# GpSimd's gathers of graph edges wait for their rows to land, and the edge batches are dealt out anew over three stages

## The chip, the cores and the metric

One Trainium2 chip, one core of it. The metric is the device time of the whole kernel in microseconds (us), the median of several runs; lower is better.

## What is computed

Two layers of a graph network over 1250 nodes with 1024 features. Each layer adds to the nodes a graph part, a linear-attention part and an expert part. The change touches the graph part of layer 0 alone, which scores every edge (21250 of them, self loops included):

```python
xl = (x @ Wl).reshape(n, H, D)
xr = (x @ Wr).reshape(n, H, D)
msg = xl[src] + xr[dst]
act = jnp.where(msg > 0, msg, NEG_SLOPE * msg)
e = jnp.einsum('ehd,hd->eh', act, att)
```

with 4 heads of 64. The kernel stores `xl` and `xr` in DRAM as rows of 260 float32 (256 features and four values that stand for the linear share of the activation), and the scores of the edges in a DRAM table with a cell for each pair of nodes. The softmax over each node's edges and the weighted sums come later, from that table.

## The kernel before

The program is a sequence of phases with a barrier behind each: no engine starts the next phase before all have ended the last. Three phases in a row carry the edge work beside work of their own: `count_phase` counts the edges between node tiles (one-hot rows by DVE and ACT, products by TensorE, ten tiles t), `mix_phase` computes q, k, v and the attention sums for eight pairs of heads, `output_phase` the attention's output projection (eight parts k, then four column slabs g of ten tiles). TensorE's matmuls fill the last two.

An edge column is 128 edges, one per partition; a batch b is two columns (`EB`), and there are 84 batches (`BATCHES`). The class `Edges` holds the work:

- `gather(b, j)`: POOL issues two indirect DMAs for column j, rows of `xl` by the source node into `gl` and rows of `xr` by the target node into `gr`, 128 rows of 1040 bytes each. The buffers are a ring of `RING` = 6 batches; a batch may be gathered when DVE has done the batch six before it (semaphore `s_e`). Each gather adds 16 to the semaphore `s_g` of its slot.
- `EdgeTurns.step`: DVE waits until all four gathers of batch u have landed, then does four operations (add, scale, reduce, add) that give the scores. `self.u` counts batches.
- `scatter(b, j)`: POOL waits for DVE's batch (`s_e`, for j = 0 only), then for the column's predecessor to have landed (`s_sc`), and issues one indirect DMA that writes 128 x 4 scores to the table.
- `gpsimd(pool, first, end)`: POOL's program. It gathers the first `AHEAD` = 5 batches, and then for each b from `first` to `end` the batch b + 5, with a scatter of an earlier batch behind each column. `written(b)` says how far the scatters have got: 8 batches behind at first (`LAG`), and from batch `COUNT_BATCHES` on one less with each batch, down to 1. So seven steps there scatter two batches. Ahead of the first scatter, `diagonal` waits for the fill of the table (DMAs from SP) and writes the self loops.

POOL's three shares are `gpsimd(0, 24)`, `gpsimd(24, 72)` and `gpsimd(72, 84)`, so it gathers batches 0 to 28 in the count phase, 29 to 76 in `mix_phase` and 77 to 83 in `output_phase`. DVE's shares are batches 0 to 23 (some at the end of each tile t), 24 to 71 (after the six units of `EDGE_AFTER` in each of the eight pairs of heads) and 72 to 83 (two ahead of part k = 0, one each ahead of k = 1, 4 and 7, then at set tiles of the slabs; 18 places in all, used while batches are left). DVE works in order, so a step that waits holds all of DVE's work behind it, the low parts of the split operands among it, for which TensorE waits.

Of the kernel before, what the change touches and what calls it, by code (L numbers as in the profile page):

```python
# [16 lines left out]
D = 1024  # L17
# [272 lines left out]
HD = HID // HEADS  # L290
# [3 lines left out]
EB = 2  # L294
BATCHES = -(-EDGE_COLS // EB) + 1
ET = EB * BATCHES
RING = 6
AHEAD = 5
LAG = 8
COUNT_BATCHES = 24  # L300
E_N = 8
EARLY = CHUNKS[2][0] // R
DEEP = 3
ROWS = 4
TREE_END = 80
SLAB_BATCHES = 6
MIX_END = COUNT_BATCHES + SLAB_BATCHES * (D // (2 * HD))
PAIRS = EDGES // (2 * R)
KH = HID // P
XW = HD + 2  # L310
# [158 lines left out]
class Edges:  # L469
# [50 lines left out]
    def gather(self, pool, b, j):  # L520
# [3 lines left out]
        for row, (buf, x) in enumerate(((self.gl, self.xl), (self.gr, self.xr))):  # L524
            pool.indirect_dma_start(buf[:, slot, j, :], None, x, self.at(row, EB * b + j)).then_inc(self.s_g[slot], 16)  # L525

    def scatter(self, pool, b, j):
        if j == 0:
            pool.wait_ge(self.s_e, b + 1)
        k = EB * b + j  # L530
        pool.wait_ge(self.s_sc, 16 * (T + 1) + 16 * k)
        pool.indirect_dma_start(self.scores, self.at(2, k), self.e[:, k, :], None).then_inc(self.s_sc, 16)  # L532
# [10 lines left out]
    def written(self, b):  # L543

        return max(0, b + 1 - max(1, LAG - max(0, b - COUNT_BATCHES)))

    def gpsimd(self, pool, first, end):
        if first == 0:
            pool.wait_ge(self.s_cell, 1)
            for b in range(AHEAD):  # L550
                for j in range(EB):
                    self.gather(pool, b, j)
        for b in range(first, end):
            done = range(self.written(b - 1) if b else 0, self.written(b))
            if 0 in done:
                self.diagonal(pool)
            for j in range(EB):
                if b + AHEAD < BATCHES:
                    self.gather(pool, b + AHEAD, j)
                for d in done[:1]:  # L560
                    self.scatter(pool, d, j)
            for d in done[1:]:
                for j in range(EB):
                    self.scatter(pool, d, j)
        if end == BATCHES:
            for d in range(self.written(end - 1), end):
                for j in range(EB):
                    self.scatter(pool, d, j)
            pool.wait_ge(self.s_sc, 16 * (T + 1) + 16 * ET)
# [145 lines left out]
def count_phase(nc, ident, at, deg_inv, heavy, counts, edges):  # L715
    spans, node, local, ends, nil, pm = counts.spans, counts.node, counts.local, counts.ends, counts.nil, counts.pm
    TURN = HOTS_DEEP
    with Phase(nc, "count") as ph:
# [14 lines left out]
        with nc.Block() as block:  # L733
            @block.sync
            def _(sp):
                counts.fill.issue(sp, len(counts.fill.left))
                for t in range(T):
                    sp.wait_ge(s_sb, t + 1)
                    move_rows(sp, at[t], a_tr, s_st)
                sp.wait_ge(s_st, LANDED * T)  # L740

            @block.gpsimd
            def _(pool):
                edges.gpsimd(pool, 0, COUNT_BATCHES)

            @block.vector
            def _(dve):
# [4 lines left out]
                for t in range(T):  # L752
                    lo, num, base = spans(dve, t)
                    with dve.Fori(0, num) as i:
                        for j in range(TURN):
# [3 lines left out]
                                              ALU.is_equal).then_inc(s_hot, 1)  # L759
                    while todo.u < COUNT_BATCHES * (t + 1) // T:  # L760
                        todo.step()
# [558 lines left out]
EDGE_AFTER = (("q", 0), ("kv", 1), ("kv", 4), ("kv", 7), ("q", 1), ("q", 2))  # L1320
# [4 lines left out]
def mix_phase(nc, name, act_hi, act_lo, wq, wk, wv, biases, sum_eps, flip, ident, mixt, output, edges=None):  # L1325
# [8 lines left out]
    flat = [(-1, "w", c) for c in W_ORDER]  # L1334
# [12 lines left out]
    with Phase(nc, name) as ph:  # L1347
# [60 lines left out]
        with nc.Block() as block:  # L1408
# [44 lines left out]
            @block.gpsimd  # L1453
            def _(pool):
                pool.memset(one[:, :], 1.0).then_inc(s_one, 1)
                pool.memset(eps[:, :], 1e-6).then_inc(s_one, 1)
                pool.memset(sums_f[:, :], 0.0).then_inc(s_zero, 1)
                if edges is not None:
                    edges.gpsimd(pool, COUNT_BATCHES, MIX_END)

            @block.vector
            def _(dve):
# [5 lines left out]
                def start(g, kind, j):  # L1468
                    if kind == "kv" and has_y:
                        U = unit(g, kind, j)  # L1470
                        if j == 0:
                            dve.wait_ge(s_bias, 32 * g + 32)
                        dve.wait_ge(s_kv, T * g + j + 1)
                        room(U)
                        dve.tensor_tensor(y[0:R, U % 3, 0:2 * PAIR], bank[bank_of((g, kind, j))][0:R, 0:2 * PAIR],
                                          bias_kv[:, :], ALU.add).then_inc(s_y, 1)
# [39 lines left out]
                def finish(g, kind, j):  # L1516
                    if kind in ("kv", "q"):
                        U, (p, n) = unit(g, kind, j), width(kind, j)
                        dve.wait_ge(s_hi, U + 1)
                        if kind == "q":  # L1520
                            o = CHUNKS[j][0]
                            dve.tensor_tensor(q[1][:, o:o + n], y[:, U % 3, 0:n], q[0][:, o:o + n].bitcast(F32),
                                              ALU.subtract).then_inc(s_lo, 1)
                        elif has_y:
                            dve.tensor_tensor(kv[1][:, j, 0:n], y[0:R, U % 3, 0:n], kv[0][:, j, 0:n].bitcast(F32),
                                              ALU.subtract).then_inc(s_lo, 1)
                        else:
                            dve.tensor_tensor(kv[1][:, j, 0:PAIR], y[0:R, U % 3, 0:PAIR],
                                              kv[0][:, j, 0:PAIR].bitcast(F32), ALU.subtract)
                            dve.tensor_tensor(kv[1][:, j, PAIR:n], bank[bank_of((g, kind, j))][0:R, PAIR:n],  # L1530
                                              kv[0][:, j, PAIR:n].bitcast(F32), ALU.subtract).then_inc(s_lo, 1)
                    elif kind == "n" and g < SLABS - 1:
                        o, n = CHUNKS[j]
                        dve.wait_ge(s_rec, NC * g + j + 1)
                        dve.tensor_tensor(num[:, o:o + n], bank[bank_of((g, "n", j))][:, 0:n], num[:, o:o + n], ALU.mult) \  # L1535
                           .then_inc(s_num, 1)
                    elif kind == "pair":
                        dve.wait_ge(s_shi, g + 1)
                        dve.tensor_tensor(sums[1][:, :], sums_f[:, :], sums[0][:, :].bitcast(F32), ALU.subtract) \
                           .then_inc(s_slo, 1)  # L1540
# [9 lines left out]
                dve.wait_ge(s_zero, 1)  # L1550
                todo = edges.turns(dve, COUNT_BATCHES) if edges is not None else None
                for i in range(len(flat) + 2):
                    if i < len(flat):
                        start(*flat[i])
                    first = 2 <= i and flat[i - 2][1] == "pair"
                    if first:
                        finish(*flat[i - 2])
                    if 1 <= i <= len(flat):
                        middle(*flat[i - 1])
                    if i >= 2 and not first:  # L1560
                        finish(*flat[i - 2])
                    if todo is not None and i < len(flat) and flat[i][1:] in EDGE_AFTER:
                        todo.step()

            @block.scalar
# [216 lines left out]
def output_phase(nc, name, act_hi, act_lo, mixt, output, ident, resid, dst, edges=None, turn=None, load=None):  # L1782
# [10 lines left out]
    with Phase(nc, name) as ph:  # L1793
# [33 lines left out]
        with nc.Block() as block:  # L1827
# [42 lines left out]
            @block.gpsimd  # L1870
            def _(pool):
                pool.memset(nil[:, :], 0.0).then_inc(s_nil, 1)
                if edges is not None:
                    edges.gpsimd(pool, MIX_END, BATCHES)

            @block.vector
            def _(dve):
                def split(g, c):
                    dve.wait_ge(s_whi, WC * g + c + 1)
                    whole, (hi, lo) = chunk(c, g % 2)  # L1880
                    dve.tensor_tensor(lo, whole, hi.bitcast(F32), ALU.subtract).then_inc(s_wlo, 1)
# [8 lines left out]
                for c in range(WC):  # L1890
                    split(0, c)
                todo = edges.turns(dve, MIX_END) if edges is not None else None
                for _ in range(2):
# [221 lines left out]
def before_steps(ph, nc):  # L2115
# [25 lines left out]
    def tensor(pe, out, mask):  # L2141
# [4 lines left out]
        return ins  # L2146

    return ones, gpsimd, vector, ready, tensor


# [8 lines left out]
def pick_steps(ph, nc, prob, s_prob, most):  # L2159
# [47 lines left out]
    def vector(dve):  # L2207
# [29 lines left out]
        dve.wait_ge(s_picked, 1)  # L2237

    return picked, b_tensor, gpsimd, tensor, vector


# [1255 lines left out]
```

## Time and profile before

| | us |
|---|---|
| median of 3 runs | 3106.46 |
| lowest and highest run | 3099.95, 3109.15 |
| the profiled execution, as timed | 3114.77 |
| its span in the profile | 3113.1 |
| TensorE matmul busy in it | 2674.5 (86%) |
| DVE, ACT, POOL busy in it | 1623.6, 948.7, 807.0 |

The profile is of one execution. Its times count from the start of the span; a row of the timeline gives the start, the duration, the engine, the line of the kernel, the operation with what it writes and reads, and in brackets the idle time of the engine ahead of it with what ended that. "POOLq L68" as what ended it is the barrier between phases. A DMA's row is the time that its issue takes on the engine, not its transfer. "PEclk" is the granted share of TensorE's full clock.

### The profile page before, as it was taken

The numbers are of one execution on the slowest core, as the hardware profiler recorded it, in microseconds if no ns is written. First come the engines' busy times: TensorE is split into PE (matmuls) and PEld (weight loads), VectorE is DVE, ScalarE is ACT, GpSimd is POOL, SyncE is SP. The second block draws the span as 40 slices with busy tenths as digits, with TensorE's granted clock in tenths as the row PEclk, the third lists the DMA queues.
The fourth block names the chain that finished last, engine by engine and source line by source line (L and its number), as shares of the span: only waits on it lengthen the run. The fifth ranks groups of instructions, "written<-read, shape, count | busy, mean of one in ns | idle before, by whom it ended". The sixth has DMA issues, their size and how long they took to land. (4 is left out here: it accounts for less than half of the span.)

```text
span 3113.1 us, 51737 instructions
## 1 busy us (share of the span) xinstructions
PE 2674.5 (86%) x19258; PEld 2526.1 (81%) x19258; DVE 1623.6 (52%) x3227; ACT 948.7 (30%) x1933; POOL 807.0 (26%) x790
## 2 busy tenths in 40 slices
PE   3887699999594988599968999899999989999278
PEld 3755599999594887588858999899998989998267
DVE  7477477777543775655535222254546232227455
ACT  4366333333202553054411000243334020001043
POOL 0277656777630332122210000000000000001244
PEclk7889899999896897599989999999999999999589
DMA  9573323343548871277654111111104561124173
GB/s 223 154 200 95 116 75 115 102 120 92 161 130 182 215 202 53 76 209 200 178 122 114 45 43 31 51 55 32 58 29 120 164 156 60 61 70 138 28 264 125
DMA packets 221773, 362.95 MB, mean 117 GB/s; under 512 B 38358, under 2 KB 164950, under 8 KB 220299
## 3 DMA queue, kind: packets, MB, share of 16 engines
q1 hardware_dynamic: 185117, 278.93, 31.7%
q0 software_dynamic: 36432, 80.98, 10.1%
q8 instruction: 148, 2.42, 0.3%
q14 instruction: 76, 0.62, 0.1%
HBM read 272.99 MB, written 98.18 MB: 119 GB/s over the span
## 5 line engine op out<-in xcount | busy, mean ns | idle before, releaser
L317 PE MATMUL mix_bank<-mix_wkv_hi,layer_act_hi 128*125 128x256 f32 x1280 | 360.7, 282 | 0.0
L318 PE MATMUL mix_bank<-mix_wkv_lo,layer_act_hi 128*125 128x256 f32 x1280 | 359.4, 281 | 0.0
L319 PE MATMUL mix_bank<-mix_wkv_hi,layer_act_lo 128*125 128x256 f32 x1280 | 359.0, 280 | 0.0
L317 PEld LDWEIGHTS mix_bank<-mix_wkv_hi,layer_act_hi 128*125 128x125 f32 x1280 | 237.7, 186 | 1.1 <-DVE sums_num L1535 0.2
L318 PEld LDWEIGHTS mix_bank<-mix_wkv_lo,layer_act_hi 128*125 128x125 f32 x1280 | 238.1, 186 | 0.2
L319 PEld LDWEIGHTS mix_bank<-mix_wkv_hi,layer_act_lo 128*125 128x125 f32 x1280 | 237.9, 186 | 0.0
L525 POOL DMA_INDIRECT edge_gl<-xl,edge_idx x168 | 171.8, 1023 | 190.7 <-POOLq L68 128.9
L532 POOL DMA_INDIRECT scores<-edge_e,edge_idx x168 | 180.0, 1071 | 141.0 <-DMA scores<-edge_e,edge_idx 93.4
L317 PE MATMUL out_bank<-out_w_hi,layer_act_hi 128*125 128x256 f32 x640 | 185.3, 289 | 10.2 <-DVE layer_act_lo L1900 8.0
L2977 PE MATMUL sage_pagg<-sage_z_hi,sage_cnt 125*125 125x256 f32 x800 | 193.0, 281 | 0.0
L2977 PE MATMUL sage_pagg<-sage_z_lo,sage_cnt 125*125 125x256 f32 x800 | 192.8, 281 | 0.0
L317 PE MATMUL sage_pown<-sage_ws_hi,layer_act_hi 128*125 128x256 f32 x640 | 182.2, 285 | 8.3 <-DVE sage_ws_lo L2789 4.9
L317 PE MATMUL sage_pz<-sage_wn_hi,layer_act_hi 128*125 128x256 f32 x640 | 181.8, 284 | 8.3 <-DVE sage_wn_lo L2789 7.6
L525 POOL DMA_INDIRECT edge_gr<-xr,edge_idx x168 | 170.6, 1016 | 51.2 <-issue 49.1
L318 PE MATMUL out_bank<-out_w_lo,layer_act_hi 128*125 128x256 f32 x640 | 181.6, 284 | 0.0
L319 PE MATMUL out_bank<-out_w_hi,layer_act_lo 128*125 128x256 f32 x640 | 181.3, 283 | 0.0
L318 PE MATMUL sage_pown<-sage_ws_lo,layer_act_hi 128*125 128x256 f32 x640 | 181.2, 283 | 0.0
L319 PE MATMUL sage_pown<-sage_ws_hi,layer_act_lo 128*125 128x256 f32 x640 | 181.2, 283 | 0.0
L318 PE MATMUL sage_pz<-sage_wn_lo,layer_act_hi 128*125 128x256 f32 x640 | 180.5, 282 | 0.0
L319 PE MATMUL sage_pz<-sage_wn_hi,layer_act_lo 128*125 128x256 f32 x640 | 180.1, 281 | 0.0
L844 PE MATMUL count_pa<-count_hot_s,count_hot_d 125*125 125x416 bf16 (+1 forms) x624 | 131.4, 370 | 26.3 <-DVE count_hot_s L758 23.2
L317 PE MATMUL mix_bank<-layer_act_hi,mix_wq_hi 128*128 128x416 f32 (+1 forms) x384 | 137.1, 357 | 15.1 <-DVE mix_wq_lo L1495 15.1
(554 smaller groups left out, 7535.3 us busy)
## 6 DMA issues: line engine op xcount, KB each, us to landing
ffn_raw<-in_L_ffn_w_dram SPq DMA_DIRECT2D x16, 2048.0 KB, 12.6
scores<-targets_hole SPq DMA_DIRECT2D x40, 546.9 KB
gat_sc<-scores SPq DMA_DIRECT2D x10, 2187.5 KB
ffn_raw<-in_L_ffn_W_dram SPq DMA_DIRECT2D x16, 1024.0 KB, 7.1
mix_raw<-in_L_mix_w_qkv_dram SPq DMA_DIRECT2D x24, 512.0 KB
sage_cnt<-at SPq DMA_DIRECT2D x20, 546.9 KB
layer_slab<-in_L_gnn_W_neigh_dram SPq DMA_DIRECT2D x8, 1024.0 KB, 5.4
layer_slab<-in_L_gnn_W_self_dram SPq DMA_DIRECT2D x8, 1024.0 KB, 5.4
```

The source lines that it names most:

```text
L317: pe.matmul(out, lhs[0], rhs[0], start=first, stop=False)
L318: pe.matmul(out, lhs[0], rhs[1], start=False, stop=False)
L319: return pe.matmul(out, lhs[1], rhs[0], start=False, stop=last)
L525: pool.indirect_dma_start(buf[:, slot, j, :], None, x, self.at(row, EB * b + j)).then_inc(self.s_g[slot], 16)
L532: pool.indirect_dma_start(self.scores, self.at(2, k), self.e[:, k, :], None).then_inc(self.s_sc, 16)
L844: ins = pe.matmul(pa[:, c, 0:n], hot_d[:, j, :], hot_s[:, j, o:o + n], start=False, stop=False)
L2977: ins = pe.matmul(pagg[u % 2][:, 0:SLAB], cnt[:, t, k, :], z[s][:, k, :], start=(k, s) == (0, 0), stop=(k, s) == (T - 1, 1))
```

## The change

POOL waits, after the two gathers of each column, until both have landed, before it goes on to a scatter or another gather. Its share of a phase now ends with the gather of the last batch that DVE does in that phase: the bounds of its three shares move down by `AHEAD`. DVE's shares become 22, 46 and 16 batches, so that POOL gathers 0 to 21, 22 to 67 and 68 to 83 in the three phases. In `mix_phase` the last two of the 48 places of `EDGE_AFTER` stay empty. The lag of the scatters now runs down from batch 22 on.

```diff
-COUNT_BATCHES = 24
+COUNT_BATCHES = 22
...
-SLAB_BATCHES = 6
-MIX_END = COUNT_BATCHES + SLAB_BATCHES * (D // (2 * HD))
+MIX_END = COUNT_BATCHES + 46
...
+    def landed(self, pool, b, j):
+
+        pool.wait_ge(self.s_g[b % RING], 32 * EB * (b // RING) + 32 * (j + 1))
...
             for b in range(AHEAD):
                 for j in range(EB):
                     self.gather(pool, b, j)
+                    self.landed(pool, b, j)
...
                 if b + AHEAD < BATCHES:
                     self.gather(pool, b + AHEAD, j)
+                    self.landed(pool, b + AHEAD, j)
                 for d in done[:1]:
                     self.scatter(pool, d, j)
...
-                edges.gpsimd(pool, 0, COUNT_BATCHES)
+                edges.gpsimd(pool, 0, COUNT_BATCHES - AHEAD)
...
-                    edges.gpsimd(pool, COUNT_BATCHES, MIX_END)
+                    edges.gpsimd(pool, COUNT_BATCHES - AHEAD, MIX_END - AHEAD)
...
-                    if todo is not None and i < len(flat) and flat[i][1:] in EDGE_AFTER:
+                    if todo is not None and i < len(flat) and flat[i][1:] in EDGE_AFTER and todo.u < MIX_END:
                         todo.step()
...
-                    edges.gpsimd(pool, MIX_END, BATCHES)
+                    edges.gpsimd(pool, MIX_END - AHEAD, BATCHES)
```

## Rows read from the trace of the kernel before

**Rows 1.** Busy time by stretch: the three phases with edges; columns in the first line.

```profile
core 0: us, PE busy (x) PEld busy (x) DVE busy (x) ACT busy (x) POOL busy (x), PEclk, DMA share, GB/s
135.30:359.80 224.50, 156.17 (x786) 109.51 (x786) 163.22 (x310) 137.45 (x402) 164.78 (x159) 0.86 0.53 148
359.80:808.10 448.30, 419.08 (x3072) 413.59 (x3072) 313.25 (x617) 155.21 (x393) 307.00 (x305) 0.97 0.35 101
808.10:951.80 143.70, 128.44 (x1034) 126.43 (x1034) 72.62 (x118) 19.16 (x24) 57.74 (x55) 0.94 0.53 152
```

**Rows 2.** Timeline of DVE: the fourth edge step of two adjacent pairs of heads.

```profile
711.01 0.69 DVE L587 TENSOR_TENSOR edge_gl<-edge_gl,edge_gr 128x520 f32<-128x520 f32 x1
...
763.01 0.69 DVE L587 TENSOR_TENSOR edge_gl<-edge_gl,edge_gr 128x520 f32<-128x520 f32 x1
```

**Rows 3.** Timeline at the two seams: last of DVE, last and first of POOL.

```profile
339.96 0.14 DVE L769 TENSOR_SCALAR all_heavy<-targets_pm 1x1 int32<-1x1 f32 x1
...
351.58 1.00 POOL L532 DMA_INDIRECT scores<-edge_e,edge_idx  x1 [0.30 <-issue]
359.84 0.20 POOL L1455 MEMSET mix_one<- 125x128 f32 x1 [7.26 <-POOLq L68]
...
785.98 0.59 DVE L1511 COPY sums_y<-mix_bank 128x416 f32<-128x416 f32 x1 [0.56 <-PE mix_bank L319]
...
802.18 1.00 POOL L532 DMA_INDIRECT scores<-edge_e,edge_idx  x1 [0.30 <-issue]
808.10 0.52 POOL L1872 MEMSET out_nil<- 128x512 bf16 x1 [4.92 <-POOLq L68]
```

**Rows 4.** POOL's groups by line, 361 to 780 us: count, busy and mean, idle.

```profile
L532 POOL DMA_INDIRECT scores<-edge_e,edge_idx x104 | 110.2, 1060 | 71.4 <-DMA scores<-edge_e,edge_idx 43.1 <-issue 22.6 <-DVE edge_e L591 5.7
L525 POOL DMA_INDIRECT edge_gr<-xr,edge_idx x90 | 89.6, 996 | 27.4 <-issue 25.3 <-DMA scores<-edge_e,edge_idx 2.1
L525 POOL DMA_INDIRECT edge_gl<-xl,edge_idx x90 | 89.1, 990 | 32.0 <-issue 25.8 <-DVE edge_e L591 6.2
```

**Rows 5.** Timeline of POOL and DVE: the two steps that waited for a gather.

```profile
505.94 0.95 POOL L525 DMA_INDIRECT edge_gr<-xr,edge_idx  x1 [0.31 <-issue]
514.75 0.95 POOL L525 DMA_INDIRECT edge_gr<-xr,edge_idx  x1 [0.30 <-issue]
...
509.62 0.70 DVE L587 TENSOR_TENSOR edge_gl<-edge_gl,edge_gr 128x520 f32<-128x520 f32 x1 [0.91 <-DMA edge_gr<-xr,edge_idx]
517.51 0.70 DVE L587 TENSOR_TENSOR edge_gl<-edge_gl,edge_gr 128x520 f32<-128x520 f32 x1 [3.91 <-DMA edge_gr<-xr,edge_idx]
```

**Rows 6.** Timeline of POOL: scatters that wait for the scatter before them.

```profile
834.84 1.76 POOL L532 DMA_INDIRECT scores<-edge_e,edge_idx  x1 [3.95 <-DVE edge_e L591]
...
844.03 2.23 POOL L532 DMA_INDIRECT scores<-edge_e,edge_idx  x1 [4.84 <-DMA scores<-edge_e,edge_idx]
...
909.87 0.97 POOL L532 DMA_INDIRECT scores<-edge_e,edge_idx  x1 [1.87 <-DMA scores<-edge_e,edge_idx]
912.25 0.97 POOL L532 DMA_INDIRECT scores<-edge_e,edge_idx  x1 [1.41 <-DMA scores<-edge_e,edge_idx]
```

**Rows 7.** Beside the fill: software queue from 135.26 to 188 us; busy time by stretch.

```profile
q0 software_dynamic: 1712, 4.77, 32.1%
...
155.00:165.00 10.00, 7.35 (x26) 4.73 (x27) 5.83 (x12) 4.84 (x17) 7.63 (x8) 0.66 1.08 279
...
185.00:195.00 10.00, 8.78 (x52) 6.53 (x50) 9.40 (x18) 6.81 (x21) 4.54 (x6) 1.00 0.94 288
195.00:205.00 10.00, 5.29 (x18) 3.44 (x19) 6.47 (x14) 4.64 (x16) 7.87 (x8) 0.66 0.56 166
```

**Rows 8.** POOL's groups by line, 135 to 188 us; the diagonal's, 135 to 356.

```profile
L525 POOL DMA_INDIRECT edge_gl<-xl,edge_idx x20 | 21.8, 1091 | 134.7 <-POOLq L68 128.9 <-issue 5.5 <-DVE edge_e L591 0.3
L525 POOL DMA_INDIRECT edge_gr<-xr,edge_idx x19 | 19.3, 1015 | 5.8 <-issue 5.8
...
L540 POOL DMA_DIRECT2D scores<-layer_loops x10 | 5.6, 572 | 0.0
```

## The prediction

> **What bounds the kernel now.** I read the stages first, then each engine at their seams. The table by stage [rows 1] cuts out the three stages in which the edges of the first graph layer are scored: the count stage (135.3 to 359.8 us), the projections (359.8 to 808.1) and the output projection (808.1 to 951.8). The reader is to see that TensorE is busy for 419 of 448 us of the projections, at a granted clock of 0.97 (the upper of its two levels, 2.4 GHz, nearly throughout), so its matmuls set the pace there. One head pair takes 52.0 us: the same step, the fourth edge batch of a pair, comes at 711.01 and again at 763.01 [rows 2]. Six batches lie in it, one per 8.7 us.
>
> The seams tell something else. DVE ends its count work at 340.1 and its projections at 786.6, yet POOL is still issuing until 352.6 and 803.2, and only then does the next stage open, at 359.8 and 808.1 [rows 3]. So POOL, not the arithmetic, ends both stages: 16.6 us of waiting at the second seam, at most 12.5 at the first. The cause is that POOL gathers five batches more than DVE uses in the stage.
>
> POOL is far from idle inside the stage. A column of edges costs it one gather of xl, one of xr and one scatter, 0.99, 1.00 and 1.06 us on average [rows 4], each with a gap of 0.30 us ahead of it [rows 3]: 0.99 + 1.00 + 1.06 + 3 x 0.30 = 3.95 us, 7.9 us a batch of two columns. Against 8.7 us of demand POOL has 0.8 us of slack per batch. That is the number on which this change turns.
>
> **The new wait and its price.** After each pair of gathers POOL now stands until both have landed. Queued behind it on POOL are the column's scatter and all later gathers; behind those gathers stands DVE, and behind DVE's in-order queue the splits that TensorE needs. No row shows POOL waiting for a gather, so the price has to be bounded. DVE waited for one twice [rows 5]: the gather issued at 514.75 ended its issue at 515.70 and DVE went on at 517.51, 1.81 us later; the one that ended at 506.89 let DVE go on at 509.62, 2.73 us later. These include DVE's own restart. I take 2.0 for the landing, nearer the lower, because plain scatter landings are short too (idle of 1.41 and 1.87 us [rows 6]).
>
> POOL's restart comes on top. Those two scatter waits differ by 0.46 us: the longer is that of a batch's first column, which stands on one wait more. Behind the new wait a scatter has one or two further waits. So I add the ordinary 0.30 and one 0.46, 0.75 in all; the ends are 0, and 0.30 + 2 x 0.46 = 1.2. The stand from the end of the second gather to the scatter is then 2.75 us (ends 1.8 and 3.9) in place of 0.30, and the column is 0.99 + 0.30 + 1.00 + 2.75 + 1.06 + 0.30 = 6.40 us, 12.8 a batch against 8.7 wanted. POOL becomes the bound, and its lookahead of five batches cannot help, since it falls behind all the time.
>
> The trace's 1.81 to 2.73 us can be laid beside a rule: the Trainium skill, "DMA: Bandwidth & Descriptors", section "Anatomy of one DMA — SWDGE (gpsimd) path", puts a GpSimd-issued transfer at about 2.0 us fixed plus its bytes over 436 GB/s, most of it the confirmation that the last byte landed. By that the second gather (128 rows of 1040 B) takes an estimated 2.3 us, inside the two rows, and the sum below would be some 45 us more (0.3 us on each of about 150 columns). It speaks against a wait per column, for nearly all of that fixed part can overlap other issues only while nobody waits for it.
>
> **Count stage.** POOL starts at 135.3 beside the fill of the score table. Up to 188 us the software queue moved 4.77 MB [rows 7], 0.09 MB/us, so a column's 0.27 MB alone takes 2.9 us there. 39 gathers had been issued by then [rows 8] and 4.77 / 0.133 = 36 moved, a lag of three or 3 x 1.47 = 4.4 us. With a restart I take a stand of 5.2 us, so 1.09 + 0.30 + 1.02 + 5.2 = 7.6 us a column (ends of the stand 2.9 and 6.5). The fill eased off between 185 and 205 (DMA share 0.94, then 0.56 [rows 7]); with fewer gathers beside it I let it end at 190. By then 7 columns are done instead of 20. Of the 44 that this stage now needs, 37 remain: 19 without a scatter, with one wait less, at 1.09 + 0.30 + 1.02 + 2.5 = 4.91 (93 us), 18 with one at 1.09 + 0.30 + 1.02 + 2.75 + 1.06 + 0.30 = 6.52 (117 us), and the diagonal's DMAs, some 6 us [rows 8]. 190 + 93 + 117 + 6 = 406. Closing the stage took 7.3 us after POOL's last issue (352.58 to 359.84 [rows 3]) and DVE's last results add about 1: the projections start near 414, **55 us later** (ends 25 and 85). The 14 columns and 14 scatters that this stage no longer does are in that count; at 6.52 us each they would be 91 more.
>
> **Projections.** 46 batches, so 92 columns x 6.40 = 589 us, and 14 scatters more while the lag of the scatters runs down from 8 batches to 1, each its 1.06 and a wait of 1.64 (the mean of 1.41 and 1.87 [rows 6]): 38. Batch 67, the last, lies ready 626 us after the stage opens. DVE's 46th step stood at 763.01 - 359.84 = 403 us. From it to DVE's end is 23.6 us (763.01 to 786.57), then 4.9 to the next stage (as from POOL's end at 803.18 to 808.10 [rows 3]); POOL's tail of 16.6 us is gone, since it now ends first. 626 + 23.6 + 4.9 = 655 against 448: **206 us more**.
>
> **Output projection.** 16 batches instead of 12 on DVE, and nothing gathered ahead: 32 columns x 6.40 = 205 us. Loads run beside the first half, and a scatter landed 7.4 us late there (issued until 836.60, next issue 844.03 [rows 6]); I add 2 us on 12 columns, 24 (ends 0 and 60). Behind the last gather stand 12 scatters, one after the other at 0.97 + 1.64 = 2.6 us: 31, plus 2 to start and land. DVE and TensorE have seven of 40 tile products left after the last batch (128 us / 40 x 7 = 22 us [rows 1]) and end ahead of that. 262 and the 4.9 of the other seam make 267 against 143.7: **123 us more**. DVE's four extra steps, each three operations of 0.69 us [rows 5] and a short one, are hidden by the wait; were POOL quick, they would cost up to 9 us.
>
> **Sum.** 55 + 206 + 123 = 384 us on the profiled execution's 3114.8: 3499. That execution is 8.3 us over the median of the runs shown (3106.5), so 384 on the median gives **3490 us**. Nothing behind the three stages changes.
>
> **The rivals.** *The waits are hidden, or pass at once, and the tails are saved: faster.* The mechanism: a POOL that keeps up no longer holds the two seams. It gives 16.6 at the second, up to 7 at the first (DVE's 340.1 to 352.6, less the last store behind it), less up to 9 for DVE's extra steps: about 3090. It decides below a column of 8.7 / 2 = 4.33 us, a stand of 0.68 us in place of 0.30. The shortest DMA wait in any row is 1.41; and the wait counts only what this column's own two gathers add to its slot, so it can't pass early. 4 in 100, and 1 in 100 for within 9 us of no change (0.3%, about what a measurement of this kernel can tell).
>
> *The stand is cheap, 1.8 us everywhere:* 0.95 less on 142 columns, the fill and the loads at their lower ends, about 185 less, 3305. It needs a restart of nothing, which the 0.46 speaks against. So 9 in 100 for a time between 3300 and 3345.
>
> *TensorE's clock falls.* In the count stage, where TensorE stops and starts, the granted clock is 0.66 in one stretch of ten microseconds (155 to 165 [rows 7]) and 0.86 over all [rows 1]. Behind a slow POOL TensorE would work 8.7 of every 12.8 us. At a mean of 0.86 its work stretches to 10.1 us and is still covered; below 8.7 / 12.8 = 0.68 it is not. At the lower level throughout (1.2 GHz) 419 us become 838, the projections some 865, 210 more than forecast: 3700. The Trainium skill, "TensorE: Matmul & The Clock Gate", section "HAM oscillation — how this bites in real kernels", describes such a loop, whose waits for DMA drop the clock before every piece of work. The stage nearest to it in kind here kept 0.86, so 7 in 100, reckoned as above 3630.
>
> *The stand is dear,* 3.9 us as in the longer row with two more waits: 1.15 more on 142 columns, 163, about 3653. 6 in 100 for above 3630 this way.
>
> **How the numbers follow.** Forecast 73 in 100, cheap stand 9, clock 7, dear stand 6, faster 4, same 1. The likeliest time is 3490. Stands of 2.1 to 3.3 us move it by -92 and +78 (142 columns), the fill by 15 and the loads by 35 either way; toward the clock a little more is left: 3345 to 3630. Slower by over 0.3%: 73 + 9 + 7 + 6 = 95.
>
> **What would show it.** Right: POOL's idle ahead of scatters named after gathers, about 2.7 us, 168 times less those in the fill; DVE idle ahead of its edge step in nearly every batch of the projections; six batches in about 77 us; seams closed by DVE, with no POOL tail at the second. Wrong: six batches still in 52 us (the wait is hidden), or a stand outside 1.8 to 3.9. A projections stage with TensorE busy throughout at about half the clock would show the clock's rival.

## The result, and the profile after

The changed kernel takes **3447.4 us** (median; 3434.3 to 3463.2) against 3106.9 for the kernel before on the same chips: **1.1102** times as long [1.1074, 1.1131]. That is 340.5 us more, against 384 in the prediction. The profiled execution has a span of 3445.5 us. Its busy time by stretch answers to [rows 1]; the lines are what precedes the edge work, the count stage, the projections, the output projection, and all the rest:

```profile
core 0: us, PE busy (x) PEld busy (x) DVE busy (x) ACT busy (x) POOL busy (x), PEclk, DMA share, GB/s
0.00:126.10 126.10, 69.92 (x354) 63.31 (x354) 73.23 (x190) 43.35 (x80) 4.87 (x15) 0.85 0.76 188
126.10:394.20 268.10, 161.04 (x786) 112.71 (x786) 159.77 (x302) 137.53 (x402) 119.22 (x117) 0.79 0.42 110
394.20:1020.80 626.60, 461.81 (x3072) 450.82 (x3073) 310.54 (x609) 154.25 (x393) 301.25 (x294) 0.85 0.25 71
1020.80:1287.20 266.40, 143.18 (x1034) 140.06 (x1034) 80.23 (x134) 19.12 (x24) 114.68 (x109) 0.76 0.36 100
1287.20:3445.50 2158.30, 1889.82 (x14012) 1802.36 (x14012) 1001.40 (x1992) 593.24 (x1034) 272.20 (x256) 0.91 0.40 111
```

The count stage grew by 43.6 us (224.5 to 268.1), the projections by 178, the output projection by 123: 344 together, against the predicted 55 + 206 + 123. The rest took 2161 us before and 2158 after; over the profiles of the experiments it lies between 2148 and 2166. The edge work opened 9 us earlier than before (126.1 against 135.3), in a stretch whose code is the same; in the experiments below it opens between 130 and 140. A count stage whose code is that of the kernel before took 224 to 235 us in three profiles. So a stage of a single profile carries some 10 us of scatter, and only larger steps are read from one; totals are compared by the ratios.

In the projections TensorE is now busy 462 of 627 us, where it was 419 of 448 [rows 1]. POOL's groups there answer to [rows 4] (busy and mean, then the idle time ahead, with what ended it):

```profile
L535 POOL DMA_INDIRECT scores<-edge_e,edge_idx x106 | 122.5, 1156 | 250.1 <-DMA edge_gr<-xr,edge_idx 222.9 <-DMA scores<-edge_e,edge_idx 27.3
L524 POOL DMA_INDIRECT edge_gl<-xl,edge_idx x92 | 90.0, 979 | 28.0 <-issue 28.0
L524 POOL DMA_INDIRECT edge_gr<-xr,edge_idx x92 | 88.2, 959 | 28.0 <-issue 25.6 <-DMA scores<-edge_e,edge_idx 2.1 <-DVE edge_e L596 0.3
```

The idle time of the scatters has a releaser that no row of before shows: the second gather of the column, 222.9 us ahead of 92 of them, 2.42 us each. The busy times of the gathers hardly moved. The waits of the same stretch (total, times, longest) show who is next in the queue:

```profile
DVE edge_gl L592 <- DMA edge_gr<-xr,edge_idx: 272.4, 45, 14.1
POOL scores L535 <- DMA edge_gr<-xr,edge_idx: 222.9, 92, 5.1
PE mix_pkv L316 <- DVE mix_kv_lo L1530: 94.4, 8, 25.9
PE mix_bank L316 <- DVE mix_wq_lo L1500: 46.3, 8, 11.7
```

DVE stands ahead of 45 of its 46 edge steps, where two such waits are shown before [rows 5], and TensorE stands for the splits behind it in DVE's queue. One batch on POOL's timeline:

```profile
716.38 1.33 POOL L535 DMA_INDIRECT scores<-edge_e,edge_idx  x1 [2.05 <-DMA edge_gr<-xr,edge_idx]
718.02 0.97 POOL L524 DMA_INDIRECT edge_gl<-xl,edge_idx  x1 [0.31 <-issue]
719.29 0.95 POOL L524 DMA_INDIRECT edge_gr<-xr,edge_idx  x1 [0.30 <-issue]
722.31 1.00 POOL L535 DMA_INDIRECT scores<-edge_e,edge_idx  x1 [2.06 <-DMA edge_gr<-xr,edge_idx]
723.61 0.97 POOL L524 DMA_INDIRECT edge_gl<-xl,edge_idx  x1 [0.30 <-issue]
724.89 0.95 POOL L524 DMA_INDIRECT edge_gr<-xr,edge_idx  x1 [0.30 <-issue]
727.96 1.33 POOL L535 DMA_INDIRECT scores<-edge_e,edge_idx  x1 [2.12 <-DMA edge_gr<-xr,edge_idx]
```

From scatter to scatter it is 5.93 and 5.65 us; the stand is 2.05 to 2.12, ahead of the first scatter of a batch (two further waits) as ahead of the second (one). DVE's edge steps, six batches apart, answer to [rows 2]:

```profile
642.79 0.70 DVE L592 TENSOR_TENSOR edge_gl<-edge_gl,edge_gr 128x520 f32<-128x520 f32 x1 [7.71 <-DMA edge_gr<-xr,edge_idx]
...
716.13 0.70 DVE L592 TENSOR_TENSOR edge_gl<-edge_gl,edge_gr 128x520 f32<-128x520 f32 x1 [7.63 <-DMA edge_gr<-xr,edge_idx]
```

That is 73.3 us where 52.0 were and 77 were predicted. The seams answer to [rows 3]: POOL's last issue of each stage, the first instruction of the next, and DVE's last edge step of the projections:

```profile
389.04 1.33 POOL L535 DMA_INDIRECT scores<-edge_e,edge_idx  x1 [2.09 <-DMA edge_gr<-xr,edge_idx]
394.20 0.20 POOL L1460 MEMSET mix_one<- 125x128 f32 x1 [3.83 <-POOLq L68]
...
1000.00 0.70 DVE L592 TENSOR_TENSOR edge_gl<-edge_gl,edge_gr 128x520 f32<-128x520 f32 x1 [7.34 <-DMA edge_gr<-xr,edge_idx]
...
1000.25 1.33 POOL L535 DMA_INDIRECT scores<-edge_e,edge_idx  x1 [2.02 <-DMA edge_gr<-xr,edge_idx]
1020.79 0.52 POOL L1877 MEMSET out_nil<- 128x512 bf16 x1 [19.21 <-POOLq L68]
...
1274.41 0.97 POOL L535 DMA_INDIRECT scores<-edge_e,edge_idx  x1 [1.41 <-DMA scores<-edge_e,edge_idx]
1287.20 0.17 POOL L1070 MEMSET gat_vals<- 125x80 f32 x1 [11.82 <-POOLq L68]
```

At the second seam POOL now ends 19 us ahead of the next stage, in place of 4.9: its tail is gone. The stage was late all the same, since its last batch came late.

### The profile page after: what moved, and what is told of

It reads as the page before. It is cut to its first block and busy times, and to the rows that moved or that the text cites. A ratio compares the mean times of both kernels' runs of the same rounds, so it can differ in the third digit from the quotient of the medians.

```text
span 3445.5 us, 51816 instructions
## 1 busy us (share of the span) xinstructions
PE 2725.8 (79%) x19258; PEld 2569.3 (75%) x19258; DVE 1625.2 (47%) x3227; ACT 947.5 (27%) x1933; POOL 812.2 (24%) x790
## 3 DMA queue, kind: packets, MB, share of 16 engines
q1 hardware_dynamic: 185117, 278.93, 28.8%
q8 instruction: 148, 2.42, 0.3%
## 5 line engine op out<-in xcount | busy, mean ns | idle before, releaser
L317 PE MATMUL mix_bank<-mix_wkv_lo,layer_act_hi 128*125 128x256 f32 x1280 | 361.8, 283 | 0.0
L535 POOL DMA_INDIRECT scores<-edge_e,edge_idx x168 | 193.7, 1153 | 411.4 <-DMA edge_gr<-xr,edge_idx 361.8
L592 DVE TENSOR_TENSOR edge_gl<-edge_gl,edge_gr 128x520 f32<-128x520 f32 x84 | 58.8, 699 | 471.5 <-DMA edge_gr<-xr,edge_idx 471.5
L316 PE MATMUL out_bank<-out_w_hi,layer_act_hi 128*125 128x256 f32 x640 | 193.4, 302 | 77.6 <-DVE layer_act_lo L1905 41.7
L316 PE MATMUL mix_bank<-layer_act_hi,mix_wq_hi 128*128 128x416 f32 (+1 forms) x384 | 144.0, 375 | 59.8 <-DVE mix_wq_lo L1500 59.8
L317 PE MATMUL out_bank<-out_w_lo,layer_act_hi 128*125 128x256 f32 x640 | 188.5, 295 | 0.0
L316 PEld LDWEIGHTS out_bank<-out_w_hi,layer_act_hi 128*125 128x125 f32 x640 | 128.8, 201 | 80.1 <-DVE out_w_lo L1886 28.1
```

The lines of the kernel that those rows point to most:

```text
L316: pe.matmul(out, lhs[0], rhs[0], start=first, stop=False)
L317: pe.matmul(out, lhs[0], rhs[1], start=False, stop=False)
L592: link(dve.tensor_tensor(gl, gl, gr, ALU.add))
```

## The experiments

My theory: the price is the time from the end of a column's second gather until it has landed, which POOL used to fill with its next issues. Rivals: the moved shares cost the time (POOL opens a stage without batches gathered ahead), the added instructions cost it, or fewer transfers in flight. Ratios are to the kernel before.

**The shares without the wait, and the wait without the shares.** The first is the changed kernel less the calls of the wait:

```diff
-                    self.landed(pool, b, j)
...
-                    self.landed(pool, b + AHEAD, j)
```

> The changed kernel without its wait: POOL's shares still end with the gathers that DVE wants in the stage, 22, 46 and 16 batches. Theory (the stand behind each column is the whole cost): the stand of 2.1 us in 168 columns is gone, a batch costs POOL about 7.9 us again against 8.7 wanted, so 3080 to 3140 us, within 1.5% of the kernel before. A little over it is possible, because nothing is gathered ahead when the projections open, and the seven loops that scatter two batches there cost POOL some 13 us each, which may hold DVE by up to 27 us, against the 16.6 us of POOL's tail that go. Rival (the new shares cost it, because each stage opens without gathered batches): 3300 us or more.

The second is the kernel before with the wait, its shares as they were:

```diff
+    def landed(self, pool, b, j):
+        pool.wait_ge(self.s_g[b % RING], 32 * EB * (b // RING) + 32 * (j + 1))
...
                     self.gather(pool, b, j)
+                    self.landed(pool, b, j)
...
                     self.gather(pool, b + AHEAD, j)
+                    self.landed(pool, b + AHEAD, j)
```

> The kernel before with the wait alone, shares of 24, 48 and 12 batches and five batches gathered ahead over the seams. Theory: POOL is the bound in all three stages, and its work is the same 168 columns, so the time is near that of the changed kernel: 3400 to 3450 us. Only where it is spent moves: the count stage grows by some 85 us (14 columns and 14 scatters more), the output projection falls to about 145 us. Rival (the new shares cost it): 3110 to 3200 us.

Measured: 3168.4 us, **1.0181** [1.0143, 1.0220], and 3429.8 us, **1.1024** [1.0985, 1.1063]. So the wait carries most of it: 1.1102 less 1.0181 is 0.092, some 286 of the 342 us. On the old shares it adds 0.1024, some 318 us, so the parts depend on the order in which they are added: the new shares cost 56 us without the wait and 24 with it. In the second kernel the loss moved forward as expected: its count stage took 352 us, its output projection 163 (145 expected). But the first kernel is outside what I expected: the shares alone are no gain, they cost 56 us. Its stages (count, projections, output projection):

```profile
132.40:353.60 221.20, 167.83 (x786) 116.70 (x786) 160.22 (x302) 137.86 (x402) 119.03 (x117) 0.82 0.49 133
353.60:816.20 462.60, 423.43 (x3072) 417.18 (x3072) 309.09 (x609) 155.27 (x393) 292.94 (x293) 0.96 0.33 96
816.20:1020.20 204.00, 134.99 (x1034) 131.85 (x1034) 80.60 (x134) 19.11 (x24) 112.06 (x110) 0.84 0.47 131
```

Sixty of the 123 us by which the output projection grew are there without any wait. On its DVE timeline the first steps of that stage each wait for a gather, as does one in the run-down of the scatters' lag in the projections (the first line):

```profile
487.35 0.70 DVE L590 TENSOR_TENSOR edge_gl<-edge_gl,edge_gr 128x520 f32<-128x520 f32 x1 [12.68 <-DMA edge_gr<-xr,edge_idx]
826.31 0.70 DVE L590 TENSOR_TENSOR edge_gl<-edge_gl,edge_gr 128x520 f32<-128x520 f32 x1 [5.92 <-DMA edge_gr<-xr,edge_idx]
834.74 0.70 DVE L590 TENSOR_TENSOR edge_gl<-edge_gl,edge_gr 128x520 f32<-128x520 f32 x1 [6.08 <-DMA edge_gr<-xr,edge_idx]
```

**Which part of the shares costs.** Both diffs are against the changed kernel without the wait. One kernel without the wait has the new sizes (22, 46 and 16) but gathers five batches ahead over both seams; the other looks ahead over the second seam alone:

```diff
-                edges.gpsimd(pool, 0, COUNT_BATCHES - AHEAD)
+                edges.gpsimd(pool, 0, COUNT_BATCHES)
...
-                    edges.gpsimd(pool, COUNT_BATCHES - AHEAD, MIX_END - AHEAD)
+                    edges.gpsimd(pool, COUNT_BATCHES, MIX_END)
...
-                    edges.gpsimd(pool, MIX_END - AHEAD, BATCHES)
+                    edges.gpsimd(pool, MIX_END, BATCHES)
```

> The kernel before, no wait, five batches gathered ahead over both seams, with shares of 22, 46 and 16 batches in place of 24, 48 and 12. It separates the sizes of the shares from the gathers ahead. Theory (of the 60 us that the shares cost without the wait, the greater part is the start of each stage without gathered batches): DVE's waits in the projections all but vanish, the stage is some 433 us, the output projection 150 to 165 with four more batches; 3105 to 3125 us in all. Rival (the sizes themselves cost it): 3135 us or more.

```diff
-                    edges.gpsimd(pool, COUNT_BATCHES - AHEAD, MIX_END - AHEAD)
+                    edges.gpsimd(pool, COUNT_BATCHES - AHEAD, MIX_END)
...
-                    edges.gpsimd(pool, MIX_END - AHEAD, BATCHES)
+                    edges.gpsimd(pool, MIX_END, BATCHES)
```

> The kernel without the wait and with shares of 22, 46 and 16, but POOL gathers five batches ahead over the second seam again. In the run without the wait POOL ended the projections at 774 us and DVE at 816, so five batches of 8 us fit there, and the output projection lost 60 us. Theory (that loss is the start without gathered batches, which POOL, at 8 us a batch, can't make good): the projections stay at 463 us, the output projection falls to 145 to 160, 3105 to 3130 us in all. Rival (the loss is the four more batches on DVE and POOL): above 3150 us.

Measured: 3113.4 us, **0.9983** [0.9962, 1.0005], and 3145.9 us, **1.0098** [1.0073, 1.0123]. The sizes cost nothing in all. Opening the projections without gathered batches costs 0.0115 (36 us), opening the output projection so 0.0083 (26 us): the output projection is back at 162.5 us, from 204, while the projections took 466.5 in place of 462.6. The second kernel missed my range of 3105 to 3130 us, and its rival's 3150 as well: I had put the whole loss at the second seam, and more than half of it belongs to the first. Added in this order, the four parts of the change are then -5, +36, +26 and, with the wait, +286.

**The wait kept, the landing covered.** The changed kernel, but each wait asks for the batch before, whose gathers were issued earlier:

```diff
     def landed(self, pool, b, j):
-        pool.wait_ge(self.s_g[b % RING], 32 * EB * (b // RING) + 32 * (j + 1))
+        if b:
+            pool.wait_ge(self.s_g[(b - 1) % RING], 32 * EB * ((b - 1) // RING + 1))
```

> The changed kernel with as many waits, 166 of 168, but each asks for the batch before the one just issued: at the first column of a batch the column asked for was issued some 3.6 us before, at the second it has long landed. Theory (the price is the landing time with nothing else issued meanwhile): the landing of 1.84 us lies behind the scatter and the next two issues, so the time is that of the kernel without the wait, within 15 us. Rivals: the wait instruction itself costs 0.3 us or more (50 us or more over the kernel without it), or fewer gathers in flight slow the transfers (well over it).

Measured: 3174.5 us, **1.0213** [1.0174, 1.0251], 6 us above the kernel with no wait at all, with intervals that overlap. Its POOL groups over the span:

```profile
L535 POOL DMA_INDIRECT scores<-edge_e,edge_idx x168 | 176.5, 1050 | 147.2 <-DMA scores<-edge_e,edge_idx 107.7 <-issue 36.6 <-DVE edge_e L596 2.9
...
L524 POOL DMA_INDIRECT edge_gl<-xl,edge_idx x168 | 171.9, 1023 | 202.7 <-POOLq L68 124.0 <-issue 48.7 <-DMA edge_gr<-xr,edge_idx 28.8
```

The changed kernel has 447 us of POOL's idle time named after the second gather, in 168 stands; here 28.8 are left. So the instruction is not the price: the same wait, asked one batch later, is nearly always met. The late wait also leaves at most three columns in flight at a time, so a bound of that size costs nothing; a bound of one column can't be told apart from the wait itself.

**The dose.** Half the waits (one per batch, after its second column, at both calls), and twice as many (one after each gather), both against the changed kernel:

```diff
-                    self.landed(pool, b + AHEAD, j)
+                    if j == EB - 1:
+                        self.landed(pool, b + AHEAD, j)
```

> The changed kernel with one wait per batch, behind the gathers of its second column, 84 waits in place of 168. Theory: a batch costs POOL 7.9 - 0.3 + 2.1 = 9.7 us against 12 with two stands and 8.7 wanted, so POOL still sets the pace but barely: projections about 510 us, output projection about 210, count stage about 222, in all 3230 us (3190 to 3280), that is, more than half of the loss gone with half of the waits. Rival (each wait costs a fixed price on the path): exactly half of the 340 us goes, 3277 us.

```diff
             pool.indirect_dma_start(buf[:, slot, j, :], None, x, self.at(row, EB * b + j)).then_inc(self.s_g[slot], 16)
+            if row == 0:
+                pool.wait_ge(self.s_g[slot], 32 * EB * (b // RING) + 32 * j + 16)
```

> The changed kernel with a wait behind each gather, 336 waits in place of 168. Theory (POOL is the bound in all three stages, so each further stand lengthens the kernel in full): a stand of 2.1 in place of a gap of 0.3 us, 168 times, some 300 us, and more beside the fill: 3720 to 3800 us. Rival (part of each stand is hidden): well under 3700 us.

Measured: 3278.4 us, **1.0541** [1.0491, 1.0590], and 3778.2 us, **1.2149** [1.2120, 1.2179]. With 0, 84, 168 and 336 waits the ratio is 1.0181, 1.0541, 1.1102 and 1.2149: per wait 1.3 us for the first 84, 2.1 for the next, 1.9 for the last 168 (each step of the ratio times 3107). My number for the half dose left the 56 us of the shares out. The total can't tell the theory from a price in plain proportion: 3278 us is near the top of my range, and it is the rival's 3277 as well. The stages tell more. Those of the half dose (count stage and projections; 222 and 510 us were expected):

```profile
132.20:351.50 219.30, 156.59 (x786) 109.90 (x786) 158.83 (x302) 137.55 (x402) 118.53 (x118) 0.86 0.52 134
351.50:889.10 537.60, 443.77 (x3072) 434.23 (x3073) 309.89 (x609) 156.00 (x393) 299.66 (x294) 0.91 0.28 83
```

To the count stage the first dose added nothing (221.2 without waits, 219.3 with one per batch, 268.1 with two): without waits POOL's last issue there ended at 308.4 us, 45 us ahead of the next stage, and with one per batch at 347.7, so that POOL's slack took the first dose. In the projections the same dose added 75 us. The groups of the double dose show that each gather now has its stand:

```profile
L537 POOL DMA_INDIRECT scores<-edge_e,edge_idx x168 | 191.3, 1139 | 384.8 <-DMA edge_gr<-xr,edge_idx 335.1 <-DMA scores<-edge_e,edge_idx 49.7
...
L524 POOL DMA_INDIRECT edge_gr<-xr,edge_idx x168 | 163.3, 972 | 410.2 <-DMA edge_gl<-xl,edge_idx 406.9 <-issue 3.3
```

406.9 us in 168 stands is 2.42 each, ahead of an issue that stands on nothing else.

**The tails.** The prediction valued a POOL tail taken off the seams at 16.6 us and up to 7. Two kernels move a little of POOL's work over the seams, the first at both (one batch and three), the second two batches at the second, with no wait and the old sizes:

```diff
-                edges.gpsimd(pool, 0, COUNT_BATCHES)
+                edges.gpsimd(pool, 0, COUNT_BATCHES - 1)
...
-                    edges.gpsimd(pool, COUNT_BATCHES, MIX_END)
+                    edges.gpsimd(pool, COUNT_BATCHES - 1, MIX_END - 3)
...
-                    edges.gpsimd(pool, MIX_END, BATCHES)
+                    edges.gpsimd(pool, MIX_END - 3, BATCHES)
```

> The kernel before, no wait, shares of 24, 48 and 12, with POOL's shares cut only so far that it ends with DVE: one batch less at the first seam (four gathered ahead), three less at the second (two ahead). Theory (POOL's tails hold the two seams, and POOL has little to spare inside the stages): the first seam opens some 6 us sooner, the second 16 us sooner, and the output projection gives back 0 to 8 us, since three batches more are gathered there: 3084 to 3096 us. Rival (what stands at the seams is not POOL): no change, 3106 us. Rival (the gathers ahead are needed, as in the kernel without the wait, whose output projection is 60 us longer): 3120 us or more.

```diff
-                    edges.gpsimd(pool, COUNT_BATCHES, MIX_END)
+                    edges.gpsimd(pool, COUNT_BATCHES, MIX_END - 2)
...
-                    edges.gpsimd(pool, MIX_END, BATCHES)
+                    edges.gpsimd(pool, MIX_END - 2, BATCHES)
```

> The kernel before, no wait, with only POOL's share of the projections cut, by two batches (three gathered ahead in place of five). Theory: POOL's tail of 16.6 us there goes, the output projection pays 0 to 5 of it back: 3089 to 3096 us. Rival (not POOL's tail): no change, 3106 us.

Measured: 3110.3 us, **0.9992** [0.9977, 1.0006], and 3112.1 us, **0.9986** [0.9968, 1.0003]. Neither gave the 10 to 22 us that I expected. The projections shrank as read (448 to 431 and 433), but the output projection grew from 144 to 160 and 150, and DVE now waits for gathers there, in the first kernel

```profile
L587 DVE TENSOR_TENSOR edge_gl<-edge_gl,edge_gr 128x520 f32<-128x520 f32 x12 | 8.4, 704 | 34.8 <-DMA edge_gr<-xr,edge_idx 34.8
```

where it waited for none before (28.4 us in the second kernel). In the first kernel the 17 us that came off the projections are all back in the output projection: work taken off POOL's end of one stage is missing at the start of the next. In the second 15 came off and 7 went back, and the total can't tell the 8 that are left from nothing.

**A stand of POOL covered by its own work.** In the kernel before, POOL does stand at times: while the lag runs down, two scatters follow each other, and the second waits for the first [rows 4, 6]. Here a scatter goes between the two gathers of a column, so that a gather lies between two scatters:

```diff
-    def gather(self, pool, b, j):
+    def gather(self, pool, b, j, between=None):
...
+            if between is not None and row == 0:
+                self.scatter(pool, *between)
...
+            todo = [(d, j) for d in done for j in range(EB)]
             for j in range(EB):
                 if b + AHEAD < BATCHES:
-                    self.gather(pool, b + AHEAD, j)
-                for d in done[:1]:
-                    self.scatter(pool, d, j)
-            for d in done[1:]:
-                for j in range(EB):
-                    self.scatter(pool, d, j)
+                    self.gather(pool, b + AHEAD, j, todo.pop(0) if len(done) > 1 else None)
+                if todo:
+                    self.scatter(pool, *todo.pop(0))
+            for d, j in todo:
+                self.scatter(pool, d, j)
```

> The kernel before, with its shares and no wait; in the seven loops that scatter two batches the scatters stand between the two gathers of a column and behind them, in place of three in a row. Theory (POOL's work is the bound over the three stages together, so a stand that is covered by POOL's own issues comes off the end): 14 stands of 1.4 to 1.9 us become gaps of 0.3 behind a gather's issue, 9 to 17 us off POOL's tail at the second seam, 3090 to 3100 us beside 3107 for the kernel before. Rival (the seam is not set by POOL's work): no change.

Measured: 3101.7 us, **0.9936** [0.9911, 0.9960], a small gain over the kernel before, and clear of none. Its scatters in the projections (with two that still belong to the count stage), and the second seam:

```profile
L534 POOL DMA_INDIRECT scores<-edge_e,edge_idx x112 | 115.2, 1028 | 52.4 <-issue 30.6 <-DMA scores<-edge_e,edge_idx 18.8 <-DVE edge_e L593 3.0
```

```profile
796.91 0.99 POOL L534 DMA_INDIRECT scores<-edge_e,edge_idx  x1 [0.30 <-issue]
802.81 0.53 POOL L1874 MEMSET out_nil<- 128x512 bf16 x1 [4.91 <-POOLq L68]
```

That is 18.8 us of waiting for scatters in place of 43.1, and POOL ends the projections 423 us after they opened (374.9), in place of 443. Unlike the moved tails this makes POOL's work shorter, and some 20 us came back as time (0.0064 of 3107; 16 us by the medians).

A wait for the column before alone was not tried: both columns of a batch count on one semaphore, so that its value can't tell which of them has landed once two are in flight. How much of the landing one column's issues would cover stays open between the changed kernel (none) and the late wait (nearly all).

## Why the prediction was right or wrong

**The mechanism held.** POOL became the bound, its lookahead did not help, DVE stood in nearly every batch, and the second seam is closed by DVE. That the price is a landing which POOL's slack of 0.8 us a batch can't hide shows in the late wait's run: cover the landing with the next issues and the price is gone.

**The stand was summed too long, and it is made up otherwise.** Predicted were 2.75 us: 2.0 to land, 0.30, and 0.46 for a further wait. With the fill and the loads the prediction's three stages hold 498 us of stands. Measured are 361.8 + 83.2 us ahead of scatters and gathers and 2.1 ahead of the diagonal's DMAs: 447 us in 168 stands, 2.66 each, and 2.42 in the projections. These 51 us too many are more than the 40 by which the sum of the stages was too high (384 against 344). The common stand is 2.05 to 2.12 whether one, two or no further waits stand behind it, so the term of 0.46 per further wait has no place in it. The 0.46 itself was read rightly: at the end of the kernel before the two values of [rows 6] keep recurring (1.88 us at 927.61, 1.40 at 929.98). It does not carry over from a stand on a scatter to one on a gather, and why not stays open.

What lifts the mean is a tail: 23 of the 92 stands of the projections are over 2.4 us, up to 5.1. In the trace's DMA packets each of these 23 has packets of another queue beside it, as have all 22 such stands of the other two stages. One of them, with the load that SP had issued just before:

```profile
709.42 0.35 SPq L1422 DMA_DIRECT2D mix_raw<-in_L_mix_Wq_dram  x1
...
710.79 1.00 POOL L535 DMA_INDIRECT scores<-edge_e,edge_idx  x1 [3.38 <-DMA edge_gr<-xr,edge_idx]
```

The 73 stands of the three stages that have none beside them took 2.00 to 2.16 us, all of them. But 33 of the 69 shorter stands of the projections have such packets too, and no run took them away, so that they lengthen a stand is likely and not shown.

The Trainium skill, "DMA: Bandwidth & Descriptors", section "Anatomy of one DMA — SWDGE (gpsimd) path", which the prediction laid beside it, gives an estimated 2.3 us for this gather; the stands of 2.05 to 2.12 lie just under that and the mean of the projections, 2.42, just over it. The sum by it was 45 us above mine and missed by more: it, too, had the 0.75 us of restart on top, for which the stands leave no room.

**Projections: 178 in place of 206.** Two terms. POOL needed 606 us to have batch 67 landed (394.2 to 1000.0), not 626, as the mean stand there was 2.42 us and not 2.75 (92 x 0.33 = 30, less a scatter that takes 1.16 in place of 1.06 us: 106 x 0.10 = 10). From the last edge step to the next stage it was 20.8 us (1000.0 to 1020.8), not 23.6 + 4.9. DVE ended at 1019.9, 0.9 us ahead of the next stage: the 4.9 is what follows POOL's end, not DVE's. And the 23.6 held two more edge steps (at 769.59 and 774.47 in the kernel before), which the changed kernel does in the next stage.

**Count stage: 44 in place of 55.** Three terms. Beside the fill the stands were longer than the 5.2 us summed: 5.4 to 8.0 in the first six, 6.6 in the mean, beyond the upper end of 6.5, so that seven columns took 59.5 us and not 54.7. Behind it they were shorter, and from there to POOL's last issue it was 204.7 us in place of 216. Three of the stands, ahead of gathers:

```profile
134.28 0.99 POOL L524 DMA_INDIRECT edge_gl<-xl,edge_idx  x1 [5.69 <-DMA edge_gr<-xr,edge_idx]
154.10 0.95 POOL L524 DMA_INDIRECT edge_gl<-xl,edge_idx  x1 [8.02 <-DMA edge_gr<-xr,edge_idx]
194.96 0.96 POOL L524 DMA_INDIRECT edge_gl<-xl,edge_idx  x1 [2.02 <-DMA edge_gr<-xr,edge_idx]
```

The third is the seam: 3.83 us after POOL's last issue, where I had carried over 7.3 and added 1. The 7.3 is no fixed cost either. Where POOL's share ends last, what follows its last issue goes by the number of batches that it gathered in the phase. At the first seam it is 7.26 us after 29 batches [rows 3], 6.77 after 28 (the first kernel of the tails), 6.28 after 27 (the new sizes with five ahead) and 3.83 after 22; at the second 4.92 after 48 and 3.94 after 46 (both kernels of the tails). The new sizes with five ahead, at the first seam and at the end of the output projection (11 batches):

```profile
366.13 0.20 POOL L1458 MEMSET mix_one<- 125x128 f32 x1 [6.28 <-POOLq L68]
...
954.73 0.17 POOL L1068 MEMSET gat_vals<- 125x80 f32 x1 [9.37 <-POOLq L68]
```

That is 0.49 us for each batch at any of the three seams. Among the trace's instructions that no row counts, POOL stands in a DRAIN for most of it (in the changed kernel's output projection from 1276.7 to 1285.6 us); why that is longer after more batches stays open.

**Output projection: 123 as predicted, for reasons half as told.** POOL ends that stage, and the scatters behind the last gather run one after the other, as read. But 60 of the 123 are there without the wait: 42 of them because the stage opens with nothing gathered (204.0 against 162.5 us), the other 19 even with five batches gathered ahead, when it has four batches more to do. The seam took 11.8 us, where 2 and 4.9 were summed. That is not the last scatter's landing: no DMA moves anything from 1276.2 us on. It is the 9.37 us of the row above and 0.49 for each of five batches more, and 11.83 without the wait as well. The 32 stands took 98 us and not 112, and the scatters made up for most of the rest (1.21 us each in place of 1.06, and the last twelve some 3 us longer in all). So the sum is right in its path, as it counted POOL's columns from the stage's start; that its terms cancel to 123 is luck, and not all of it is the wait's.

**The faster rival was mis-priced, by more than its chance tells.** It valued the shorter tails at up to 24 us once the wait is hidden, near 3090. The shares with no wait at all take 3168, and the tails cut alone give nothing clear of noise. The step of it that failed is that a tail was priced at its own seam and not at the opening of the next stage, which lives on the same gathers.

**The clock** stayed above the point where it would decide: 0.85 in the projections (0.97 before, below 0.68 wanted), and 0.78 even with 336 waits, when TensorE is busy 481 of 797 us. The granted clock is lower where TensorE waits more, but its stretched work still lay under POOL's.

## What to carry to other kernels

A queue whose issues already take 7.9 of every 8.7 us can't afford to wait for one of its own transfers: a wait right behind the issue stands for the whole landing, 2.1 us here and 2.66 in the mean, and made the kernel 1.3 to 2.1 us longer for each wait, while the same wait one batch later costs nothing clear of noise. Before a lookahead is cut to shorten the end of one stage, price the opening of the next: here 17 us came off one stage and went into the next. Look instead for places where the queue already stands, and put its own next issues there; that gave the only gain (0.9936).

## What the runs showed of the hardware

A stand on a gather ended 2.00 to 2.16 us after the issue in all 73 cases in which no other queue moved packets beside it, no matter how many met waits followed. All 45 stands over 2.4 us had such packets beside them; beside the fill of the score table the first six were 5.4 to 8.0 us. A scatter that follows a stand takes 1.33 us in many cases, and 1.00 in others; over the span it is 1153 ns in the changed kernel and 1050 with the late wait.

Where POOL ends a phase last, the next one opened 0.49 us later for each batch that POOL had worked in it, with waits and without: 3.83, 6.28, 6.77 and 7.26 us after its last issue for 22, 27, 28 and 29 batches, 9.37 and 11.82 for 11 and 16 at another seam.
